# A graph network layer: the prologue's first tile, target loads and search are rearranged over the engines

## The diff under test

- The targets are loaded once into `dst_w` (with two halo loads of 128 per row), where there were three copies (`dst_a`, `dst_b`, `dst_w`). GpSimd converts them to float32 and takes the difference of neighbours, `rise`; ScalarE turns it into `alike`; the sortedness test reads the least `rise`.
- The search has groups of 20 edges, so 10 comparisons and not 20, and a window counts as crowded when its span exceeds 108.
- The search's end is shorter: `start_i` is converted on GpSimd, and one instruction makes `flag_i`. The statistics of tile 0 follow the flag.
- Tile 0 is transposed by TensorE into the banks `P2`, without quadrant moves.
- SyncE issues the four edge loads of tile 0 ahead of the table's store, and `load_x(2, 0)` ahead of `move(1, 1)`. `X[0]` is loaded from ScalarE's queue.
- ScalarE normalizes tile 1 after the means of tile 0; the one-hot matmul of tile 1 moves into layer 2 of tile 0.

```diff
-    EP, GR = 125, 10
+    EP, GR = 125, 20
@@ helpers
+        def turned(t, c):
+            return P2[c][:] if isinstance(t, int) and t == 0 else HT[:, c, :]
@@ sync
+            def search_windows(b):
+                with sp.If(flag[0] == 0):
+                    s = [sp.value_load(start_i[0:1, k * TILES:k * TILES + 1], min_val=0, max_val=CAP) for k in range(SUB)]
+                    for k in range(SUB):
+                        sp.dma_start(ER[b][:, k, :], edge_attr[bass.ds(s[k], P), :]).then_inc(s_win[b], 16)
+                    sp.wait_ge(s_target, 2)
+                    sp.wait_ge(s_table, 1)
+                    sp.dma_start(table_dram.rearrange("(p r) o -> p r o", p=EP), table[:]).then_inc(s_tabled, 16)
+                    sp.wait_ge(s_tabled, 16)
+                    for k in range(SUB):
+                        sp.dma_start(DT[b][:, k, :], table_dram[bass.ds(s[k], P), :]).then_inc(s_win[b], 16)
...
-            sp.dma_start(dst_a[:], dst.rearrange("(p r) -> p r", p=EP)).then_inc(s_dst, 16)
-            load_x(0, 0)
...
+            sp.dma_start(dst_w[:, HALO:HALO + ER_], dst.rearrange("(p r) -> p r", p=EP)).then_inc(s_dst, 16)
+            sp.wait_ge(s_wide, 2)
+            sp.dma_start(dst_w[0:EP - 1, HALO + ER_:WIDE], after).then_inc(s_dstw, 16)
+            sp.dma_start(dst_w[1:EP, 0:HALO], before).then_inc(s_dstw, 16)
             load_x(1, 1)
...
-            sp.wait_ge(s_table, 2)
-            sp.dma_start(table_dram.rearrange("(p r) o -> p r o", p=EP), table[:]).then_inc(s_tabled, 16)
-            sp.wait_ge(s_tabled, 16)
-            load_windows(0, 0)
+            search_windows(0)
             load_windows(1, 1)
+            load_x(2, 0)
             move(1, 1)
-            load_x(2, 0)
             load_windows(2, 0)
@@ gpsimd
+            pool.tensor_copy(dst_f[:], dst_w[:]).then_inc(s_target, 1)
+            pool.wait_ge(s_target, 1)
+            pool.tensor_tensor(rise[:], dst_f[:, 1:WIDE], dst_f[:, 0:WIDE - 1], ALU.subtract).then_inc(s_rise, 1)
+            pool.tensor_copy(table[:, :, 0], dst_f[:, HALO:HALO + ER_]).then_inc(s_target, 1)
+            pool.wait_ge(s_first, 1)
+            pool.tensor_copy(start_i[:], start_f[:]).then_inc(s_starti, 1)
...
-            residual_in(0, 0)
             pool.wait_ge(s_start, 1)
...
             edges_low(0, 0)
+            residual_in(0, 0)
@@ scalar
+            act.dma_start(X[0][:], x[0:TILE, :].rearrange("(j p) d -> p j d", p=P)).then_inc(s_x[0], 16)
...
+            act.wait_ge(s_rise, 1)
+            act.activation(alike[:, 1:WIDE], rise[:], ACT.Relu, bias=ones_f[0:EP, :], scale=-1.0).then_inc(s_alike, 1)
...
             layernorm(0, 0)
-            act.wait_ge(s_ln, SUB)
-            into_quadrants(act, 0)
-            layernorm(1, 1)
             transposed_high(0)
             edges_high(0, 0)
             means_high(0)
+            layernorm(1, 1)
             edges_high(1, 1)
@@ vector
-            dve.tensor_tensor(falls[:], dst_a[:], dst_b[:], ALU.is_gt).then_inc(s_srch, 1)
-            dve.tensor_reduce(fall[:], falls[:], AX_X, ALU.max).then_inc(s_fall, 1)
-            stat(0, 0, range(SUB))
-            aggregate(0, 0)
+            dve.tensor_reduce(least[:], rise[:, HALO:HALO + ER_], AX_X, ALU.min).then_inc(s_srch, 1)
+            dve.tensor_scalar(fall[:], least[:], 0.0, None, ALU.is_lt).then_inc(s_fall, 1)
...
-            dve.tensor_copy(start_i[:], start_f[:]).then_inc(s_srch, 1)
...
-            dve.tensor_scalar(misfit[:], longest[:], float(P - GR), None, ALU.is_gt).then_inc(s_srch, 1)
-            dve.tensor_tensor(flag_f[:], PA[0:1, 0:1], misfit[:], ALU.add).then_inc(s_srch, 1)
-            dve.tensor_copy(flag_i[:], flag_f[:]).then_inc(s_start, 1)
+            dve.scalar_tensor_tensor(out=flag_i[:], in0=longest[:], scalar=float(P - GR), in1=PA[0:1, 0:1],
+                                     op0=ALU.is_gt, op1=ALU.add).then_inc(s_start, 1)
+            stat(0, 0, range(SUB))
+            aggregate(0, 0)
...
-            dve.tensor_tensor(alike[:, 1:WIDE], dst_w[:, 1:WIDE], dst_w[:, 0:WIDE - 1], ALU.is_equal).then_inc(s_runs, 1)
-            dve.tensor_copy(table[:, :, 0], dst_w[:, HALO:HALO + ER_]).then_inc(s_table, 1)
...
             dve.reciprocal(table[:, :, 1], total[:]).then_inc(s_table, 1)
+            dve.wait_ge(s_whi, 3)
+            dve.tensor_tensor(wb_lo[0:DE, :], wa_raw[0:DE, :], wa_hi[0:DE, :], ALU.subtract).then_inc(s_wblo, 1)
+            dve.tensor_tensor(wb_lo[96:P, :], b1_raw[96:P, :], b1_hi[96:P, :], ALU.subtract).then_inc(s_wblo, 1)
+            transposed_low(0)
             stat(1, 1, range(SUB))
             aggregate(1, 1)
...
-            transpose(0, 0, 0)
-            transpose(0, 0, 1)
-            transposed_low(0)
             ends(0, 0)
             onehot(0, 0)
@@ tensor
+                    if j == 2 and isinstance(t, int) and t == 0:
+                        edge_means(1, 1)
...
-                    if m == 1 and later:
+                    if m == 1 and later and not (isinstance(t, int) and t == 0):
                         edge_means(t + 1, 1 - b)
...
+            for j in range(SUB):
+                pe.wait_ge(s_ln, j + 1)
+                for c in range(CD):
+                    last = pe.transpose(P2[c][:, j * P:(j + 1) * P], HN[0][:, j, c * P:(c + 1) * P], ident[:])
```

More of the change, by code:

```diff
@@ L110, in build @@
         below = sb("below", [EP, GP, KS * TILES], BF16)
-        falls = sb("falls", [EP, ER_])
+        dst_f = sb("dst_f", [EP, WIDE])
+        rise = sb("rise", [EP, WIDE - 1])
+        least = sb("least", [EP, 1])
         fall = sb("fall", [EP, 1])
@@ L188, in build @@
         s_b2 = sem("s_b2")
-        s_zero = sem("s_zero")
         s_dst = sem("s_dst")
-        s_dstb = sem("s_dstb")
         s_wide = sem("s_wide")
         s_dstw = sem("s_dstw")
+        s_alike = sem("s_alike")
+        s_rise = sem("s_rise")
+        s_ones = sem("s_ones")
+        s_target = sem("s_target")
         s_runs = sem("s_runs")
@@ L203, in build @@
         s_srch = sem("s_srch")
+        s_first = sem("s_first")
+        s_starti = sem("s_starti")
         s_start = sem("s_start")
@@ L247, in build, with moved @@
         block = ctx.enter_context(nc.Block())
+        def moved(t, b):
+            if isinstance(t, int):
+                return MOVED * (t // 2 + b)
+            return MOVED // 2 * t + MOVED // 2 * b
         def into_quadrants(eng, b):
@@ L308, in _ @@
-            load_x(1, 1)
[L309 to L314, removed]
+            def search_windows(b):
[9 more added lines that the diff above has]
+                        sp.dma_start(DT[b][:, k, :], table_dram[bass.ds(s[k], P), :]).then_inc(s_win[b], 16)
+                with sp.Else():
+                    sp.wait_ge(s_gout, 16 * BLOCKS)
+                    sp.wait_ge(s_gid, 16)
+                    sp.wait_ge(s_gst, 1)
+                    for k in range(SUB):
+                        s = sp.value_load(start_i[0:1, k * TILES:k * TILES + 1], min_val=0, max_val=N - P)
+                        sp.dma_start(ER[b][:, k, :], g_means_dram[bass.ds(s, P), :]).then_inc(s_win[b], 16)
+                        sp.dma_start(DT[b][:, k, :], g_tab_dram[bass.ds(s, P), :]).then_inc(s_win[b], 16)
@@ new lines, in _ @@
+            sp.dma_start(dst_w[:, HALO:HALO + ER_], dst.rearrange("(p r) -> p r", p=EP)).then_inc(s_dst, 16)
+            sp.wait_ge(s_wide, 2)
+            before = bass.AP(dst.tensor, dst.offset + ER_ - HALO, [[ER_, EP - 1], [1, HALO]])
+            after = bass.AP(dst.tensor, dst.offset + ER_, [[ER_, EP - 1], [1, HALO]])
+            sp.dma_start(dst_w[0:EP - 1, HALO + ER_:WIDE], after).then_inc(s_dstw, 16)
+            sp.dma_start(dst_w[1:EP, 0:HALO], before).then_inc(s_dstw, 16)
+            load_x(1, 1)
@@ L315, in _ @@
+            sp.wait_ge(s_starti, 1)
             sp.wait_ge(s_start, 1)
             flag.append(sp.value_load(flag_i[0:1, 0:1], min_val=0, max_val=1 << 20))
[L317 to L320, removed]
-            sp.wait_ge(s_table, 2)
-            sp.dma_start(table_dram.rearrange("(p r) o -> p r o", p=EP), table[:]).then_inc(s_tabled, 16)
-            sp.wait_ge(s_tabled, 16)
@@ L352, in _ @@
         def _(pool):
-            pool.memset(dst_b[:], 1 << 20).then_inc(s_zero, 1)
-            pool.memset(b1_raw[:], 0.0).then_inc(s_zero, 1)
             pool.iota(thresholds[:], pattern=[[P, KS], [TILE, TILES]], base=0, channel_multiplier=0,
-                      allow_small_or_imprecise_dtypes=True).then_inc(s_zero, 1)
-            pool.wait_ge(s_zero, 3)
+                      allow_small_or_imprecise_dtypes=True).then_inc(s_const, 1)
+            pool.wait_ge(s_const, 1)
             pool.iota(thresholds[:, :, TILES - 1:TILES], pattern=[[P, KS], [0, 1]], base=LAST, channel_multiplier=0,
@@ L361, in _ @@
             pool.memset(ones_f[:], 1.0).then_inc(s_const, 1)
+            pool.memset(half[:], -0.5).then_inc(s_const, 1)
+            pool.memset(eps[:], EPS).then_inc(s_const, 1)
```

(89 more changed lines are left out.)

19 lines of the change are left out of this document (1 added, 18 removed).

## What the kernel has to compute

```python
h = jnp.maximum(_layernorm(x, axis=-1), 0.0)
agg = jax.ops.segment_sum(edge_features, dst, num_segments=N_NODES)
counts = jax.ops.segment_sum(ones, dst, num_segments=N_NODES)
agg = agg / jnp.maximum(counts, 1.0)[:, None]
combined = jnp.concatenate([agg, h], axis=1)
hidden = jax.nn.relu(combined @ W1 + b1)
out = x + hidden @ W2 + b2
```

## Baseline

| what | value |
|---|---|
| median of 3 runs | 1381.35 us (1381.05 to 1381.44) |
| the profiled execution: its time, its span | 1381.12 us, 1379.1 us |
| PE busy (matmul) | 1340.5 us (97%) |
| DVE (VectorE) busy | 1202.3 us (87%) |
| ACT (ScalarE) busy | 696.5 us (51%) |
| POOL (GpSimd) busy | 533.0 us (39%) |
| mean share of the DMA queue of the loads and stores | 67.0% |
| chain that ended last | PE 96%, DVE 2%, DMA 1%, SyncE's queue 1% |

### Profiler output for the unedited kernel

How to read it: one execution, slowest core, us unless ns; L and a number is a source line. 1 busy time by engine, 2 the same in 40 slices (tenths; PEclk the granted TensorE clock), 3 DMA queues, 4 the chain that set the end, 5 groups by cost and what they waited for, 6 DMA issues and landing times.

```text
span 1379.1 us, 29845 instructions
## 1 busy us (share of the span) xinstructions
PE 1340.5 (97%) x7078; PEld 1122.1 (81%) x7078; DVE 1202.3 (87%) x2979; ACT 696.5 (51%) x1280; POOL 533.0 (39%) x709
## 2 busy tenths in 40 slices
PE   2799999999999999999999999999999999999998
PEld 0588888888888888888888888888888888888887
DVE  7598989898888989898988888898889898898986
ACT  3354545455554545454555545454545555454543
POOL 4334343433333343434333343434343443434341
PEclk7899999999999999999999999999999999999999
DMA  5567676766767676867667676758676766767672
GB/s 108 89 122 136 115 143 110 138 113 135 116 132 129 119 138 113 143 111 138 114 135 115 133 131 117 133 118 142 109 141 113 136 117 131 120 129 132 118 128 56
DMA packets 424904, 169.49 MB, mean 123 GB/s; under 512 B 323190, under 2 KB 424506, under 8 KB 424892
## 3 DMA queue, kind: packets, MB, share of 16 engines
q1 hardware_dynamic: 421608, 167.40, 67.0%
q10 hardware_dynamic: 3284, 1.97, 0.8%
HBM read 66.50 MB, written 51.40 MB: 85 GB/s over the span
## 4 chain that ended last, share of the span: by engine, by line
PE 96%; DVE 2%; DMA 1%; SPq 1%; issue 0%
PE P L815 26%; PE P L817 14%; PE P L795 13%; PE P L797 13%; PE P L796 13%; PE P L804 7%; PE P L805 7%; PE PA L785 2%; PE PA L784 2%; DVE below L597 1%; DMA X<-in_x_dram 0%; DMA dst_a<-in_dst_dram 0%; SPq L275 0%; DMA table_dram<-table 0%; SPq L276 0%
## 5 line engine op out<-in xcount | busy, mean ns | idle before, releaser
L815 PE MATMUL P<-w_both,H_hi 128*128 128x512 f32 x1568 | 552.1, 393 | 4.7 <-DVE H_lo L646 4.7
L530 ACT ACTIVATE H_hi<-P 128x512 fp32r<-128x512 f32 x392 | 234.6, 599 | 509.9 <-PE P L805 509.9
L817 PE MATMUL P<-w_both,H_lo 128*128 128x256 f32 x1568 | 442.5, 282 | 0.0
L646 DVE SCALAR_TENSOR_TENSOR H_lo<-P,H_hi 128x512 fp32r<-128x512 f32 x392 | 268.8, 686 | 108.4 <-ACT H_hi L530 101.8
L815 PEld LDWEIGHTS P<-w_both,H_hi 128*128 128x128 f32 x1568 | 295.3, 188 | 71.0 <-DVE H_lo L646 6.2
L795 PE MATMUL P<-HT_hi,w_hi 128*128 128x512 f32 x784 | 316.0, 403 | 19.5 <-DVE HT_lo L638 19.5
L797 PE MATMUL P<-HT_hi,w_lo 128*128 128x512 f32 x784 | 310.8, 396 | 0.0
L796 PE MATMUL P<-HT_lo,w_hi 128*128 128x512 f32 x784 | 310.4, 396 | 0.0
L817 PEld LDWEIGHTS P<-w_both,H_lo 128*128 128x128 f32 x1568 | 297.0, 189 | 4.5
L409 POOL TENSOR_TENSOR XB<-X,b_row 128x1024 f32<-128x1024 f32 x98 | 234.9, 2397 | 137.9 <-DVE O L657 137.9
L403 POOL TENSOR_TENSOR E_lo<-ES,E_hi 128x256 fp32r<-128x256 f32 x98 | 73.1, 746 | 416.0 <-ACT E_hi L510 416.0
(11 more groups left out here) (72 smaller groups left out, 1136.9 us busy)
## 6 DMA issues: line engine op xcount, KB each, us to landing
X<-in_x_dram SPq DMA_DIRECT2D x98, 512.0 KB, 4.2
HQ<-HN SPq DMA_DIRECT2D x388, 128.0 KB, 4.2
out_dram<-O SPq DMA_DIRECT2D x97, 512.0 KB, 4.8
ER<-in_edge_attr_dram SPq DMA_DIRECT2D x392, 32.0 KB, 1.8
DT<-table_dram SPq DMA_DIRECT2D x392, 1.0 KB, 1.7
w_raw<-in_L_gnn_W_dram ACTq DMA_DIRECT2D x4, 128.0 KB, 7.2
w_raw<-in_L_gnn_W_dram ACTq DMA_DIRECT2D x2, 256.0 KB, 8.6
HQ<-HN ACTq DMA_DIRECT2D x4, 128.0 KB, 4.1
```

What stands on the lines that cost most here:

```text
L530: act.activation(H1_hi[:, m, :], bank(m)[:], ACT.Relu).then_inc(s_1hi, 1)
L646: dve.scalar_tensor_tensor(out=H1_lo[:, m, :], in0=bank(m)[:], scalar=0.0, in1=H1_hi[:, m, :], op0=ALU.max, op1=ALU.subtract).then_inc(s_1 ...
L815: pe.matmul(out_bank(j)[:], H1_hi[:, m, rows], w2_both[:, m, :, :].rearrange("p a d -> p (a d)"), start=(m == 0), stop=False)
L817: last = pe.matmul(out_bank(j)[:, 0:D], H1_lo[:, m, rows], w2_both[:, m, 0, :], start=False, stop=(m == CH - 1))
```

## A guess before measuring

TensorE bounds the kernel from about 55 us on. The store 8.0 us earlier and 3 to 4 from edge loads put the queue 11 to 12 ahead, 10 taken as gain; 1381.35 - 10.3 gives about 1371.0 us, range 1366.5 to 1375.5.

## Measured

New time over old: 0.9968, so close to no change.

The changed kernel takes 1377.25 us (median of 8 runs, 1375.82 to 1378.63), the kernel before 1381.44 us in the same comparison. The ratio is 0.9968 with a 95% interval of 0.9957 to 0.9979. It is faster by 4.2 us, where 10.3 were forecast. The profiled execution spans 1375.1 us against 1379.1.

What follows compares the result with a forecast made beforehand.

Steps and rivals of the forecast that it cites:

- Half of the comparisons, 3.9 us: In the search: ten of the twenty comparisons leave VectorE, half of 7.81 us, so the table's store goes 3.9 us earlier.
- The other side of the larger groups: In the search: a 128-node window spans over 108 edges, forcing the fallback of over 2,000 us; called unlikely.
- The neighbour comparison and the copy, 1.80 and 2.32 us: Before the table's store: both move from VectorE to other engines, part of 8.0 us that bring the store to about 18.2.
- The queue ahead by 11 to 12 us: SyncE's queue after the table's store: it stands 11 to 12 us ahead but doesn't keep all of that.
- Issuing the edge loads of tile 0 ahead of the store: In SyncE's queue: four loads go in the shadow of the table's computation, saving some 3 to 4 us more.
- the moves of tile 1 would wait for ScalarE: In SyncE's queue: these stand ahead of tile 2's windows, whose last load comes near 43.5 us, from 53.99.
- Tile 2's windows gate the end of the prologue: VectorE's use of them, from 55.74 to near 45 us, gates tile 1's transpose and tile 0's last hidden correction.
- TensorE's loop is unchanged, so the whole effect is the start: In the middle 1,220 us: nothing changes, so the effect is how much earlier unbroken TensorE work begins; 10 us taken.

## Afterwards

### Why the forecast of 10 us came out as 4

**The main cause.** The forecast was 1371.0 us and the measured time 1377.25 against 1381.44, because the search did not end sooner. Its last input was ready at 14.99 us, where it had been ready at 13.35 (the end of the comparisons); the flag came at 18.25 us, where it had come at 18.64, and that only because the statistics of tile 0 had moved behind it. The new code hangs the sortedness test, and so the flag, on two halo loads of the targets (the neighbours on either side of each row) that share the DMA engines with the rows of tiles 0 and 1 and all the weights. They were issued by 1.80 us and landed 11.45 us later; the forecast had no term for their landing. Busy times and DMA of the changed kernel in those microseconds (after the stretch: busy us and count of TensorE, its weight loads, VectorE, ScalarE and GpSimd; then TensorE's clock, the DMA share and GB/s):

```profile
2.00:4.00 2.00, 0.00 (x0) 0.00 (x0) 0.10 (x1) 0.00 (x0) 1.03 (x8) 1.00 0.85 231
4.00:6.00 2.00, 0.00 (x0) 0.00 (x0) 0.04 (x1) 0.00 (x0) 0.00 (x0) 1.00 1.06 209
6.00:8.00 2.00, 1.21 (x4) 0.32 (x4) 1.96 (x6) 0.74 (x1) 0.00 (x0) 1.00 1.08 260
8.00:10.00 2.00, 2.00 (x6) 0.40 (x5) 2.00 (x6) 0.54 (x1) 0.00 (x0) 1.00 1.12 273
10.00:12.00 2.00, 0.59 (x3) 0.08 (x1) 0.10 (x1) 0.00 (x0) 0.00 (x0) 1.00 1.09 215
```

The engines are full for ten microseconds and move 2 x (231 + 209 + 260 + 273 + 215), some 2.4 MB, of which the halos are 0.13. With everything else made to wait for the targets, the conversion began at 5.55 us and not at 13.39, the flag came at 12.30, and the kernel took 1371.19 us. That this is the forecast time is partly luck: the kernel reached its fourth step 6.8 us earlier than before the change, not 10, and 2.4 us came from the loop, which the forecast took as unchanged.

**Half of the comparisons, 3.9 us.** This step of the forecast failed: the term was on VectorE's list and not on the path. With 20 comparisons, and the tiles at the same alignment, the flag came at 18.33 us against 18.25 with 10. Before the change the comparisons did set the flag; the change brought in a later input than the work it shortened. With the halos early the chain ran through the comparisons again. The other side of the larger groups, a window too crowded for them and a fallback of over 2,000 us, did not come about.

**The neighbour comparison and the copy, 1.80 and 2.32 us.** They left VectorE as forecast. From the search's last input to the table's store it took 12.8 us before (13.35 to 26.18) and 8.9 after (14.99 to 23.86), so 4.0 us were saved of the 4.1. The statistics of tile 0 stood in this stretch in both kernels. The store came at 23.86 us, not at 18.2. The search's last input is 5.5 us of these 5.7: it was ready 1.6 us later where the forecast had it 3.9 earlier. With the halos early the store went at 17.92.

**The queue ahead by 11 to 12 us.** Issuing the edge loads of tile 0 ahead of the store was worth 4.3 us, more than the 3 to 4 of the forecast: the queue was 2.3 us ahead at the store and 6.6 at the last window load of tile 1 (36.52 for 43.09). It was 7.6 us ahead at tile 2's rows and 3.0 at its last window load (50.98 for 53.99, near 43.5 in the forecast). That the moves of tile 1 would wait for ScalarE was forecast; with ScalarE's normalization put ahead of the means the windows were used 1.4 us sooner, and the kernel took 1375.91 us.

**Tile 2's windows gate the end of the prologue.** That was forecast, and it is the second large loss. VectorE takes its list in order, and the subtraction that waits for these windows stands ahead of the transpose of tile 1 and the last low part of tile 0's hidden layer. TensorE had done the part of layer 2 that it could, stood idle for 7.31 us, and went on at the lower clock until about 57.8 us (matmuls of 0.63 us where they take 0.40 at the full clock). The kernel before had this gap too, 4.44 us long, and the lower clock until about 58.3 us; the change made it longer and earlier. The windows were used at 52.71 us, where the forecast had them near 45. So 3.0 us gained at the windows became 1.4 us at layer 1 of tile 1 (61.51 to 60.09). With only that subtraction moved behind the transposes, the kernel took 1372.99 us with the windows no earlier.

**TensorE's loop is unchanged, so the whole effect is the start.** This step failed. At the fourth step the changed kernel was 1.5 us ahead; the other 2.4 us of the 4.0 in span came from the loop, 92 steps of 13.520 us for 13.546. By the declared sizes the removed, added and halved buffers of the prologue moved X, HN and HQ from 160 bytes beyond a multiple of 256 onto one. The DMA share fell from 67.0% to 50.1% and a quadrant move landed in 3.1 us for 4.2. The kernel before, moved by an unused tile of 96 bytes, ran its loop at 13.520 us too, but lost 2.8 us of prologue and took 1380.92 us; so 2.4 us are what the placement gave the loop, not what it would give any total. The changed kernel with groups of 10, whose larger buffer put the same tiles 96 bytes beyond a multiple, took 1392.99 us with steps of 13.653 us, and 1378.53 us with an unused tile that set them right. In the loop (120 to 1320 us) TensorE was busy throughout in all of these kernels, and no row shows it waiting for a transfer; its matmuls of the rows' low part took 395 ns on average in the kernel before and 389 in the same kernel with its tiles moved. The Trainium skill, page "DMA: Bandwidth & Descriptors", section "How a descriptor splits into AXI transactions", says that a DMA transaction has to start at a 256-byte boundary, so that a descriptor that starts off one begins with a transaction from the boundary below. By that rule a 256-byte piece of a quadrant move takes two transactions and not one, and the traces agree in direction: 4.2 us to land and 3.1.

**Two subtractions that the forecast left out.** The diff also moves VectorE's low parts of the edge weights and the bias forward, to just behind the table. There they took 2.68 and 2.72 us, for 0.68 and 1.12 before, and each ended 0.6 us after GpSimd's subtraction beside it (26.02 after 25.47, 28.77 after 28.21). Put a little later they took 0.67 and 0.69; the first layer-1 matmul came 2.1 us sooner, the fourth step 0.5. The Trainium skill, page "SBUF — State Buffer", section "SBUF: two separate sides", says that VectorE with two operands in SBUF and a GpSimd instruction that reads SBUF exclude each other for a whole instruction. By that rule VectorE's subtraction has to wait for GpSimd's, and the trace agrees, with the waiting time inside the long rows: they shrink to 0.7 us once GpSimd's subtraction has ended (27.99 us in that run). The 1.80 and 2.32 us of the comparison and the copy before the change also stood beside GpSimd's work.

What stays open: whether the slower loop comes from the longer transfers or from the addresses that the engines themselves read; why it runs at 13.546 us at 160 bytes beyond a boundary and at 13.653 at 96; and whether the boundary is one of 256 bytes, since the three placements that were run would fit 64, 128 or 512 as well. With groups of 10 and the tiles set right the kernel reached the fourth step 2.1 us later than with groups of 20; TensorE's clock rose 2.2 us later in layer 1 of tile 0, and why it did is not shown. No run has the early halos and the moved subtraction together, so it is not shown that their gains of 6.1 and 4.3 us add up.

### What to carry to other kernels

When a diff puts a new input ahead of a decision, cost the landing of that input with everything that is issued in the same microseconds, and send the small load on which a chain hangs ahead of the large ones: 0.13 MB in the company of 2.4 MB cost 6 us here. Follow a gain to the next instruction that waits in order; an early queue is worth only what the latest of its loads and the engine's list behind it let through. And when a diff changes the size of any buffer, compare the addresses of the tiles that DMA moves and the step of the loop, before crediting the algorithm: moving the tiles to a multiple of 256 bytes was worth 14.5 us in one pair of runs and 0.7 in the other.

### What the runs showed of the hardware that was not expected

- The same loop takes 13.520, 13.546 or 13.653 us per step with X, HN and HQ at 0, 160 or 96 bytes beyond a multiple of 256. The share of the DMA engines is 50% in the first case and 67% in the other two, for the same bytes. That this is a rule of 256 bytes is not shown by the runs alone.
- A faster landing can cost time: in the kernel before with aligned tiles TensorE started on layer 2 sooner, waited 2.8 us in the middle, and was granted half its clock through 60 to 64 us, where it had had the full clock; 2.8 us of prologue were lost.
- Ten comparisons of VectorE took 5.03 us with GpSimd's conversion and difference beside them (the run with the halos early), and 3.93 us alone (the changed kernel).
